# Feature dot products without padding, one copy per PSUM block, and z packed in four DMAs per piece

**Trace summary.** The page is one execution under the profiler, slowest core; times in us unless marked ns, Lnnn a source line. Parts: engine busy times, 40 slices in busy tenths (PEclk is TensorE's granted clock), DMA queues, the critical chain, the costliest instruction groups (busy, mean ns, idle before and its releaser), DMA issues.

```text
span 437.6 us, 11157 instructions
## 1 busy us (share of the span) xinstructions
PE 378.8 (87%) x4450; PEld 372.6 (85%) x4450; DVE 229.6 (52%) x572; ACT 178.5 (41%) x322; POOL 311.1 (71%) x331
## 2 busy tenths in 40 slices
PE   0076889989989898989899898989899898988597
PEld 0065888989989898989899898989899898988596
DVE  5566534765463727465564727374655636344052
ACT  3453341444353444344452534354443434346051
POOL 5877777777777777777777777777777777777210
PEclk9998899999999999999999999999999999999889
DMA  7994221323323232323223142323223231222100
GB/s 191 284 275 102 76 72 51 93 67 81 80 53 108 53 101 56 101 59 91 66 54 106 49 107 53 98 59 98 62 73 84 54 106 49 71 57 66 31 10 10
DMA packets 29510, 36.74 MB, mean 84 GB/s; under 512 B 8983, under 2 KB 21589, under 8 KB 29364
## 3 DMA queue, kind: packets, MB, share of 16 engines
q0 software_dynamic: 10368, 21.03, 18.4%
q1 hardware_dynamic: 17108, 9.95, 9.2%
q10 hardware_dynamic: 2016, 5.51, 4.0%
HBM read 33.37 MB, written 0.01 MB: 76 GB/s over the span
## 4 chain that ended last, share of the span: by engine, by line
PE 40%; POOL 38%; issue 16%; DMA 2%; DVE 2%; ACT 0%; POOLq 0%; DVEq 0%
POOL rows L314 38%; PE tp L634 16%; PE gp L664 12%; PE h1p L676 4%; PE tp L645 3%; DMA rows<-in_tbl,idx 2%; PE h2p L686 2%; PE h1p L674 1%; DVE feats L344 1%; PE gp L785 1%; DVE onehot L383 0%; ACT feats L515 0%; DVE w1z L390 0%; PE gp L776 0%; PE h1p L686 0%
## 5 line engine op out<-in xcount | busy, mean ns | idle before, releaser
L314 POOL DMA_INDIRECT rows<-in_tbl,idx x320 | 308.0, 963 | 99.3 <-issue 96.0
L664 PE MATMUL gp<-feats 128*123 128x104 f32 x1024 | 122.9, 278 | 21.2 <-ACT feats L515 8.6
L634 PE MATMUL tp<-onehot,table_part 125*128 125x128 bf16 x2304 | 135.0, 222 | 7.0 <-issue 6.1
L634 PEld LDWEIGHTS tp<-onehot,table_part 125*128 125x128 bf16 x2304 | 133.6, 100 | 7.8 <-issue 7.8
L664 PEld LDWEIGHTS gp<-feats 128*123 128x123 f32 x1024 | 118.0, 194 | 24.3 <-issue 24.3
L515 ACT ACTIVATE dots<-gp 27x208 f32<-27x208 f32 x128 | 79.3, 620 | 86.9 <-PE gp L664 86.2
L515 ACT ACTIVATE feats<-tp 128x256 f32<-128x256 f32 (+2 forms) x87 | 56.5, 722 | 141.8 <-PE tp L634 75.1
L344 DVE COPY feats<-tp 128x256 f32<-128x256 f32 (+2 forms) x89 | 54.8, 671 | 113.2 <-PE tp L634 69.5
L335 DVE COPY dots<-gp 27x208 f32<-27x208 f32 x128 | 77.3, 604 | 62.1 <-PE gp L664 61.2
L645 PE MATMUL tp<-ident,rows 128*128 128x128 f32 x320 | 49.3, 277 | 26.4 <-DMA rows<-in_tbl,idx 24.3
L383 DVE TENSOR_SCALAR onehot<-hot_ids,row_of 125x384 bf16<-125x384 f16 x256 | 66.0, 321 | 4.7 <-ACT hot_ids L515 4.7
(11 more groups left out here) (35 smaller groups left out, 65.1 us busy)
## 6 DMA issues: line engine op xcount, KB each, us to landing
hot_ids<-in_hot_ids ACTq DMA_DIRECT2D x14, 384.0 KB
rows<-in_tbl,idx POOLq DMA_INDIRECT x320
dots<-in_tbl SPq DMA_DIRECT2D x6, 448.0 KB
dense<-in_dense_by_tile SPq DMA_DIRECT2D x1, 1024.0 KB, 12.7
hot_ids<-in_hot_ids SPq DMA_DIRECT2D x2, 384.0 KB
z<-dots SPq DMA_DIRECT2D x16, 39.0 KB
w<-in_W_top SPq DMA_DIRECT2D x1, 512.0 KB
z<-dots SPq DMA_DIRECT2D x16, 30.0 KB
```

The lines of the kernel that those rows point to most:

```text
L314: pool.indirect_dma_start(rows[u][:, row_at[f] * D:(row_at[f] + 1) * D], None, io[f"tbl_{f - 1}"][:, :], bass.IndirectOffsetOnAxis(idx[u][ ...
L634: last = pe.matmul(tp[b][:, s * P:(s + 1) * P], part[:, rows_at:rows_at + D], onehot[g][:, hots:hots + P], start=c == 0 and i == 0, stop=c ...
L664: last = pe.matmul(gp[h % 2][0:P - PAD + NF, c * P:c * P + PER * (NF - 1)], feats[u][:, b * PAD:(b + PER - 1) * PAD + NF], batch[:, b:b + ...
```

**Starting point.**

| what | value |
|---|---|
| median of 3 runs | 439.98 us |
| the profiled execution, its own time | 439.46 us |
| the profiled execution, span | 437.6 us |
| TensorE (PE) busy | 378.8 us, 87% |
| GpSimd (POOL) busy | 311.1 us, 71% |
| VectorE (DVE) busy | 229.6 us, 52% |
| ScalarE (ACT) busy | 178.5 us, 41% |
| chain of waits, by engine | PE 40%, POOL 38%, issue 16% |
| SyncE's queue, packs of z (L267) | 172 DMAs |

**Reference program.**

```python
e = stack([tbl_f[ids[:, f]] for f in range(26)], axis=1)          # 2048 x 26 x 128
sd = einsum('bfd,bd->bf', e, dense)                               # 26 products with the dense row
ss = einsum('bfd,bgd->bfg', e, e)                                 # products of all pairs, f < g kept
z = concatenate([dense, sd, ss[:, iu, ju]], axis=1)
h = concatenate([z, dense], axis=1)                               # 607 values
h = maximum(h @ W_top1 + b_top1, 0)                               # 512
h = maximum(h @ W_top2 + b_top2, 0)                               # 256
y = h @ W_top3
```

**Modification.**

`feats` holds 27 columns per sample, in blocks of four samples: feature by feature, four samples each. One dot-product matmul gives 104 x 104 outputs, row (g, j), column (f, j'), of which those with j = j' count. The whole 104 x 104 block is copied to `dots`: VectorE copies every even PSUM tensor, ScalarE every odd one. Thus `dots` has 104 partitions, and the values of feature g of one of the four samples lie in every fourth. Each of the 11 pieces is packed by four DMAs, one for each j, with runs of 32 values where the runs were 128. SyncE issues all 44 of a tile; for the last tile they are dealt to SyncE, ScalarE and GpSimd (18, 18 and 8). Samples are assigned to tiles in an order that matches. The last of the four layer 1 chunks comes one group of transposes later.

```diff
-    PAD = 32
-    PER = P // PAD
+    PER = 4
+    EVERY = P // PER
...
-    LAYER1_AFTER = (0, 1, 2, 3)
+    LAYER1_AFTER = (0, 1, 2, 4)
...
-    BY_POOL = 4
+
+    LAST_QUEUES = ("sp", "act", "sp", "act", "pool")
...
-        feats = [sb(f"feats{u}", [P, P * PAD]) for u in range(2)]
+        feats = [sb(f"feats{u}", [P, P * NF]) for u in range(2)]
...
-        def pack_piece(eng, u, piece, done):
+        def pack_piece(eng, u, piece, j, done):
+
             f, width, g, n, c, row = piece
-            eng.dma_start(z[u][row:row + n * width, c * P:(c + 1) * P], dots[u][g:g + n, f * P:(f + width) * P]) \
-               .then_inc(done, 16)
+            at = (g - 1) * PER + j
+            src = dots[u][at:at + (n - 1) * PER + 1:PER, f * P:(f + width) * P].rearrange("g (f b) -> g f b", b=P)
+            eng.dma_start(z[u][row:row + n * width, c * P + j * EVERY:c * P + (j + 1) * EVERY],
+                          src[:, :, j * EVERY:(j + 1) * EVERY]).then_inc(done, 16)
...
-                for piece in pieces if there(t + 1) else pieces[:-BY_POOL]:
-                    pack_piece(sp, u, piece, packed[u] if there(t + 1) else last_packed[piece[4]])
+                if not there(t + 1):
+                    pack_last(sp, "sp")
+                    return
+                sp.wait_ge(gram_copied_dve, HALVES // 2 * (t + 1))
+                sp.wait_ge(gram_copied_act, HALVES // 2 * (t + 1))
+                for piece, j in itertools.product(pieces, range(PER)):
+                    pack_piece(sp, u, piece, j, packed[u])
...
-        def copy_gram(copy, u, h, js):
-
-            dst = dots[u][:, :].rearrange("g (f c j) -> g c f j", f=NF - 1, j=PER)
-            src = gp[h % 2][:, :].rearrange("p (c n) -> p c n", c=HALF)
-            for j in js:
-                last = copy(dst[0:NF, h * HALF:(h + 1) * HALF, :, j],
-                            src[j * PAD:j * PAD + NF, :, j * (NF - 1):(j + 1) * (NF - 1)])
-            return last
+        def copy_gram(copy, u, h):
+
+            src = gp[h % 2][0:OUT, :].rearrange("p (c n) -> p c n", c=HALF)[:, :, 0:OUT]
+            dst = dots[u][0:OUT, :].rearrange("p (n c) -> p c n", c=EVERY)
+            return copy(dst[:, h * HALF:(h + 1) * HALF], src)
...
-            dst = feats[u][:, :].rearrange("d (b f) -> d f b", f=PAD)
+            dst = feats[u][:, :].rearrange("d (c f j) -> d f c j", f=NF, j=PER)
...
                 for c in range(HALF):
-                    b = (h * HALF + c) * PER
-                    last = pe.matmul(gp[h % 2][0:P - PAD + NF, c * P:c * P + PER * (NF - 1)],
-                                     feats[u][:, b * PAD:(b + PER - 1) * PAD + NF], batch[:, b:b + PER, 0:NF - 1],
-                                     start=True, stop=True)
+                    at = (h * HALF + c) * PER * NF
+                    last = pe.matmul(gp[h % 2][0:OUT, c * P:c * P + OUT], feats[u][:, at + PER:at + PER * NF],
+                                     feats[u][:, at:at + OUT], start=True, stop=True)
...
-                pe.wait_ge(packed[u], 16 * len(pieces) * (k + 1))
+                pe.wait_ge(packed[u], 16 * len(pieces) * PER * (k + 1))
```

More of the change, by code:

```diff
@@ L1 @@
 from contextlib import ExitStack
+import itertools
 import numpy as np
@@ L104, in build @@
     assert ZC == -(-PAIRS // P)
-    LAYER1_AFTER = (0, 1, 2, 3)
+    LAYER1_AFTER = (0, 1, 2, 4)
     LAYER1_AFTER_LAST = (0, 1, 2, 2)
-    BY_POOL = 4
+    LAST_QUEUES = ("sp", "act", "sp", "act", "pool")
     HALF = 8
-    HALVES = P // PER // HALF
+    HALVES = EVERY // HALF
+    OUT = PER * (NF - 1)
     def progressions(fs):
@@ L190, in build @@
         last_packed = [sem(f"last_packed{c}") for c in range(ZC)]
-        packed_by_pool = sem("packed_by_pool")
+        packed_by_pool = [sem(f"packed_by_pool{c}") for c in range(ZC)]
         h1_ready = sem("h1_ready")
@@ L252, in build @@
             room[home] = tensor, left - n
+        last_moves = {queue: [] for queue in LAST_QUEUES}
+        for i, (piece, j) in enumerate(itertools.product(pieces, range(PER))):
+            last_moves[LAST_QUEUES[i % len(LAST_QUEUES)]].append((piece, j))
         def last_h1p(c):
@@ L263, in load_hot_ids, with pack_last @@
                .then_inc(hot_ids_loaded[u], 16)
-        def pack_piece(eng, u, piece, done):
+        def pack_piece(eng, u, piece, j, done):
             f, width, g, n, c, row = piece
-            eng.dma_start(z[u][row:row + n * width, c * P:(c + 1) * P], dots[u][g:g + n, f * P:(f + width) * P]) \
-               .then_inc(done, 16)
+            at = (g - 1) * PER + j
+            src = dots[u][at:at + (n - 1) * PER + 1:PER, f * P:(f + width) * P].rearrange("g (f b) -> g f b", b=P)
+            eng.dma_start(z[u][row:row + n * width, c * P + j * EVERY:c * P + (j + 1) * EVERY],
+                          src[:, :, j * EVERY:(j + 1) * EVERY]).then_inc(done, 16)
+        def pack_last(eng, queue):
+            eng.wait_ge(gram_copied_dve, HALVES // 2 * TILES)
+            eng.wait_ge(gram_copied_act, HALVES // 2 * TILES)
+            for piece, j in last_moves[queue]:
+                pack_piece(eng, 1, piece, j, (packed_by_pool if queue == "pool" else last_packed)[piece[4]])
         @block.sync
         def _(sp):
-            ids_by_tile = io["ids"].rearrange("(p t) f -> p (t f)", p=P)
-            sp.dma_start(ids[:, :2 * FIELDS], ids_by_tile[:, :2 * FIELDS]).then_inc(first_ids_loaded, 16)
+            ids_by_tile = io["ids"].rearrange("(j c t) f -> c j (t f)", j=PER, c=EVERY)
+            sp.dma_start(ids[:, :2 * FIELDS], ids_by_tile[:, :, :2 * FIELDS]).then_inc(first_ids_loaded, 16)
             for u in range(2):
@@ L284, in _ @@
                 if s == 3:
-                    sp.dma_start(ids[:, 2 * FIELDS:], ids_by_tile[:, 2 * FIELDS:]).then_inc(ids_loaded, 16)
+                    sp.dma_start(ids[:, 2 * FIELDS:], ids_by_tile[:, :, 2 * FIELDS:]).then_inc(ids_loaded, 16)
                     sp.dma_start(dense[:, :], io["dense_by_tile"][:, :]).then_inc(dense_loaded, 16)
@@ L293, in pack @@
             def pack(u, k, t):
-                sp.wait_ge(gram_copied_dve, HALVES * (t + 1) + 2)
-                sp.wait_ge(gram_copied_act, HALVES * (t + 1) + 2)
-                for piece in pieces if there(t + 1) else pieces[:-BY_POOL]:
-                    pack_piece(sp, u, piece, packed[u] if there(t + 1) else last_packed[piece[4]])
+                if not there(t + 1):
[5 more added lines that the diff above has]
+                    pack_piece(sp, u, piece, j, packed[u])
             over_tiles(sp, pack)
@@ L323, in _ @@
             over_tiles(pool, gather)
[L325 to L328, removed]
-        def copy_gram(copy, u, h, js):
-            dst = dots[u][:, :].rearrange("g (f c j) -> g c f j", f=NF - 1, j=PER)
-            src = gp[h % 2][:, :].rearrange("p (c n) -> p c n", c=HALF)
-            for j in js:
-                last = copy(dst[0:NF, h * HALF:(h + 1) * HALF, :, j],
-                            src[j * PAD:j * PAD + NF, :, j * (NF - 1):(j + 1) * (NF - 1)])
-            return last
+            pack_last(pool, "pool")
+        def copy_gram(copy, u, h):
+            src = gp[h % 2][0:OUT, :].rearrange("p (c n) -> p c n", c=HALF)[:, :, 0:OUT]
+            dst = dots[u][0:OUT, :].rearrange("p (n c) -> p c n", c=EVERY)
+            return copy(dst[:, h * HALF:(h + 1) * HALF], src)
         def copy_features(copy, u, b, fs):
-            src = tp[b][:, :].rearrange("d (f b) -> d f b", b=P)
-            dst = feats[u][:, :].rearrange("d (b f) -> d f b", f=PAD)
+            src = tp[b][:, :].rearrange("d (f c j) -> d f c j", c=EVERY, j=PER)
+            dst = feats[u][:, :].rearrange("d (c f j) -> d f c j", f=NF, j=PER)
             for at, f, n, step in progressions(fs):
-                last = copy(dst[:, f:f + (n - 1) * step + 1:step, :], src[:, at:at + n, :])
+                last = copy(dst[:, f:f + (n - 1) * step + 1:step], src[:, at:at + n])
             return last
@@ L387, in make_onehot @@
                     made.then_inc(onehot_ready[g], 1)
-            dve.sem_inc(gram_copied_dve, 2)
             dve.memset(w1z[:, :], 0.0).then_inc(w1z_zeroed, 1)
@@ L393, in _ @@
                 stage_rows(u, u)
-            for u in range(2):
-                dve.memset(feats[u][:, :].rearrange("d (b f) -> d b f", f=PAD)[:, :, NF:], 0.0).then_inc(setup_done, 1)
             dve.memset(ones[:, :], 1.0).then_inc(setup_done, 1)
@@ L399, in _ @@
             copy(row_of32[:, :], row_of[:, :]).then_inc(setup_done, 1)
-            dve.wait_ge(setup_done, 4)
+            dve.wait_ge(setup_done, 2)
             for g in range(NH):
@@ L425, in copy_grams @@
             def copy_grams(u, t, after):
-                for h in range(HALVES):
+                for h in range(0, HALVES, 2):
                     dve.wait_ge(gram_ready, HALVES * t + h + 1)
-                    copy_gram(copy, u, h, (0, 1)).then_inc(gram_copied_dve, 1)
+                    copy_gram(copy, u, h).then_inc(gram_copied_dve, 1)
                     after(h)
```

(43 more changed lines are left out.)

**Predicted.** SyncE's issuing of 44 packing DMAs per tile was to bound the kernel: first pack at 55.6 us, 525 us for 15 tiles, 14.3 us last share, 8.1 us end, 2.4 us median over span: 605 us, range 545 to 650.

**Outcome.** Run time went up by 38.7%.

The changed kernel takes 610.48 us (median of 4 runs, 608.46 to 612.29) against 439.89 us (439.36 to 441.4): a ratio of 1.387, 95% interval 1.381 to 1.392. The profiled execution took 610.62 us, with a span of 608.8 us.

What follows compares the result with a forecast made beforehand.

Steps and rivals of the forecast that it cites:

- GpSimd paced the kernel before: GpSimd's 320 back-to-back gathers, 308.0 us busy plus 96.0 us of issue gaps, set 25.25 us per tile.
- not to half: Block copies to `dots`: the change was said to halve the number of blocks each engine copies, from ScalarE's 8 per tile.
- slack inside that period: TensorE, VectorE and ScalarE were said to have slack inside GpSimd's 25.25 us per tile.
- the old price: Packing DMAs on SyncE: each shorter DMA still costs 0.795 us, so 44 take 35.0 us per tile.
- run without gaps: SyncE between packs: no gaps, as TensorE has its dot products ready before the previous tile's pack ends.
- The last tile's share on SyncE: Last tile's packing: SyncE issues 18 of 44 DMAs at 0.795 us, 14.3 us.
- The stretch behind the last pack: From the last pack's end to the kernel's end: 8.1 us, as in the kernel before.
- The sum: Whole kernel: a span of 603 us, plus 2.4 us by which the median exceeds the span, 605 us.
- The way to the other side: Packing DMAs issue at 0.37 us, 16.3 us per tile under the gathers: about 437 us; chance of faster 0.07.

**Why the prediction was right, and where its terms were off.**

The main cause: 44 packing DMAs per tile, issued one after the other by SyncE at 0.80 us each, take 35.2 us, more than the 25.25 us in which GpSimd gathers a tile. The kernel before, with every piece packed four times so that SyncE issues 44 DMAs per tile but the last, took 606.7 us. The changed kernel, with as many short runs packed in 11 DMAs per tile, in the last tile too, took 444.9 us (the runs were read from other columns, so z did not hold the right products).

- GpSimd paced the kernel before, and the change shortens nothing there. This held. With the new matmuls and copies but 11 packing DMAs per tile, the kernel took 444.9 us against 441.1, and the chain lay 64% in the gathers and 23% in issue gaps. ScalarE's dot-product copies fell from 79.3 to 51.3 us busy and bought no time; their number fell from 8 to 2 per tile, to a quarter and not to half. TensorE's slack was smaller than "slack inside that period" sounds: busy for 378.8 us, or 23.7 us per tile, it had 40% of the chain in the kernel before, and the packs there started 24.55 us apart. GpSimd, though, had no slack: all but 3.3 of the 99.3 us of idle time between its gathers were issue gaps.
- Each new DMA was charged the old price, 0.795 us. Measured: 35.24 us per tile, 0.801 us for each of 44 with the gap behind it. The ground for it was that the price hardly depended on size before: 0.85 us for a piece of 78 rows, 0.69 us for one of 4. That held for the shorter runs too. When one DMA carried four times the runs, it held SyncE for a median of 801 ns, against 767 ns in the changed kernel, so the price barely follows the number of runs either. The Trainium skill, DMA: Bandwidth & Descriptors, section "Issuing engines are not separate DMA queues", says that starting a DMA usually takes little beside the DMA itself, and that several issuers save only this time. This case's trace is the other kind: the starting, 34.6 us in a row per tile, is the limit. What that section of the Trainium skill says of several issuers agrees: with 14 of the 44 issued by ScalarE, SyncE's part fell to 23.65 us for 30.
- SyncE was said to run without gaps, since TensorE starts a tile when the pack of two tiles earlier has landed. It did: 0.11 to 0.63 us between two packs.
- The last tile's share on SyncE was put at 14.3 us; it took 14.46.
- The stretch behind the last pack was put at 8.1 us, as before, and took 608.8 - (583.94 + 14.46) = 10.4 us. This term was mis-sized by 2.3 us, mainly because it left out TensorE's granted clock. After a wait of 4.30 us for the last piece that clock was 0.50 of full speed for 2.5 us and 0.58 for the next 4.2 us, where it was 1.00 before. Layer 2's first 8 matmuls took 2.08 us and the next 8 took 1.84 us, where they took 1.16 and 1.06 us before; that is 1.7 of the 2.3 us. The rest lies ahead of them, from the end of SyncE's pack through the last layer 1 matmuls, and was not taken apart.
- The sum was 605 us and the measured time 610.5. The span is 5.8 us above the forecast one: 3.6 us from 15 packs at 35.24 instead of 35.0 us, 2.3 us from the end; the difference of median and span was 1.7 instead of 2.4 us.

The way to the other side, an issue price of 0.37 us as for the store of the output, did not come about: none of SyncE's 678 pack DMAs took less than 0.58 us.

**What to carry to other kernels.**

Count the DMAs that one engine issues per period and multiply by the issue price in the trace, before looking at bytes. An engine that shows no busy time on the page can be the next limit: SyncE went from 8.75 us of a 25 us tile to 35. Coalescing is worth more than a saved copy on an engine with slack (the Trainium skill, DMA: Bandwidth & Descriptors, section "Rules for kernel authors", advises coalescing many small transfers; here as many short runs in a quarter of the DMAs gave back 153 us). And dealing DMAs to an engine that also copies is no free help: in the kernel with 11 DMAs for every tile but the last, ScalarE's 18 packing DMAs of the last tile stood ahead of a ReLU and held it back by 15.6 us. With 14 of the 44 DMAs per tile on ScalarE the kernel took 515.6 us, though SyncE's part had fallen to 23.65 us.

**What the runs showed that was not expected.**

The issue price varies with the piece, and not in the order of its size. Two single DMAs of the changed kernel, from the timeline of SyncE's queue:

```profile
308.43 0.58 SPq L280 DMA_DIRECT2D z<-dots  x1
...
311.37 0.75 SPq L280 DMA_DIRECT2D z<-dots  x1
```

By their place in the pack, the first reads 16 partitions and writes 48 rows, the second reads 7 and writes 21: the larger one is cheaper. What decides it was not tried.

The clock cost something too, off the main path. Busy time by engine, and the granted clock of TensorE, in four stretches of one tile of the changed kernel (after the width: PE, PEld, DVE, ACT, POOL with counts, the clock, DMA share, GB/s):

```profile
304.70:308.50 3.80, 3.80 (x18) 3.80 (x19) 2.07 (x7) 0.17 (x1) 0.00 (x0) 0.50 0.08 12
308.50:320.00 11.50, 11.14 (x108) 10.87 (x107) 7.45 (x20) 3.86 (x8) 5.03 (x6) 1.00 0.14 30
320.00:329.00 9.00, 9.00 (x156) 8.95 (x154) 0.77 (x1) 3.09 (x5) 6.87 (x8) 1.00 0.41 105
329.00:339.70 10.70, 0.13 (x3) 0.00 (x0) 1.31 (x5) 0.00 (x0) 6.97 (x8) 0.66 0.22 53
```

The same for the end of the changed kernel, then for that of the kernel before (432.40 to 435.00):

```profile
599.40:601.90 2.50, 2.29 (x10) 2.21 (x10) 0.70 (x2) 0.74 (x2) 0.00 (x0) 0.50 0.00 0
601.90:606.10 4.20, 3.71 (x17) 3.50 (x17) 0.70 (x2) 0.00 (x0) 0.00 (x0) 0.58 0.00 0
...
432.40:435.00 2.60, 2.10 (x17) 1.91 (x17) 0.71 (x3) 0.00 (x0) 0.00 (x0) 1.00 0.00 0
```

TensorE had waited 10.41 us for a pack before 304.62 us, and its first 3.8 us of work then ran at 0.50 of full speed, 1.2 GHz; the mean over the run is 0.843 where it was 0.984. Up to the last pack SyncE is the limit and the slower matmuls lie off the path; at the end the clock costs at least 1.7 us, in the two groups of layer 2 matmuls.
